# Clearing the sort buffers in pieces, loading x by groups and weights in order of use, with new engine orders

### What does this kernel compute?

```python
def reference(x, ctx, mask, g_xattn, g_ffn, Wq, Wk, Wv, P_w, U1, U2, U3, W1, W2, b2):
    # attention: softmax(q k^T / 16 + mask) v, with q from layernorm(x)
    x = x + tanh(g_xattn) * attention(layernorm(x), ctx, ctx, mask, Wq, Wk, Wv)
    # ffn on xf = layernorm(x)
    xa = xf @ P_w.T
    C1, C2, C3 = [top-3 softmax of xa @ U.T, zero elsewhere, for U in (U1, U2, U3)]
    h = gelu(sum_e C1[:, e:e+1] * (xf @ W1[e].T))       # 12 experts, 256 x 256
    y = sum_e C2[:, e:e+1] * (h @ W2[e].T) + C3 @ b2
    return x + tanh(g_ffn) * y
```

### Which lines change?

Each sort buffer (15, 19 and 16 pairs of blocks) is cleared in pieces of at most five pairs, 11 transfers instead of 3, placed between other transfers in SyncE's list; who waits for a clear waits for all its pieces. Groups 0 to 3 of x come ahead of the clears, and weight pieces stand where their product is due. ScalarE's list has the weight roundings after the attention operands, GpSimd's has the low parts later and partly behind the first scatters. The lists of all five engines and the order of the gathers (MEETS) are new; the instructions that compute are the same. The lines that only move names of constants, and the larger formula for the size of "work" (whose value stays the same), are left out here.

```diff
-G2 G3 G4 G5 G6 G7 G10 G11 G12 G13 G14 G15 G16 G17 G18 F2 F3 F4 F5 F6 G22 G23 G24 G25 G26 G27 G28 F7 F10 F11
+G2 G3 G4 G5 G6 G7 G10 G11 G12 G13 G14 G15 F2 F3 F4 F5 F6 F7 G16 G17 G18 G22 G23 G24 G25 G26 G27 G28 F10 F11
...
+    CLEAR = 5
+    CLEARS = {q: -(-n // CLEAR) for q, n in PAIRS.items()}
...
-            def cl(q):
-
-                sp.wait_ge(zeros_ready, 1)
-                sp.dma_start(sorted_in[q].rearrange("(p n) d -> p n d", p=P),
-                             zeros.rearrange("p (a d) -> p a d", a=1).to_broadcast([P, 2 * PAIRS[q], D])
+            def cl(q, part):
+
+                pairs = min(CLEAR, PAIRS[q] - part * CLEAR)
+                rows = sorted_in[q][2 * part * CLEAR * P:2 * (part * CLEAR + pairs) * P, :]
+                if part == 0:
+                    sp.wait_ge(zeros_ready, 1)
+                sp.dma_start(rows.rearrange("(p n) d -> p n d", p=P),
+                             zeros.rearrange("p (a d) -> p a d", a=1).to_broadcast([P, 2 * pairs, D])
                              ).then_inc(cleared[q], 16)
...
-            xi(0), vi(), xq(0), xq(1), wl(0), wl(1), xq(2), xi(1), cl(1), br(), xq(3), xi(2), wl(2), wl(3)
-            xi(3), cl(3), xq(4), xi(4), wl(4), wl(5), xi(5), xq(5), cl(5), wl(6), xi(6), wl(7), xq(6), xq(7)
-            wl(8), xq(8), wl(9), wl(10), xq(9), wl(11), xq(10), xq(11), xq(12), xq(13), xq(14), xq(15), xq(16)
-            xq(17), xq(18), xq(19), ld(0), ld(1), ld(2), xq(20), ld(3), xq(21), ld(4), sto(0), ld(5), sto(1)
...
+            vi(), xq(0), xi(0), xi(1), xq(1), xq(2), xi(2), xi(3), cl(1, 0), xq(3), wl(0), cl(1, 1), xq(4)
+            wl(1), cl(1, 2), xq(5), wl(2), xq(6), wl(3), cl(3, 0), xq(7), wl(4), xq(8), wl(5), br(), cl(3, 1)
+            xq(9), xq(10), cl(3, 2), cl(3, 3), xq(11), wl(6), wl(7), xq(12), cl(5, 0), xi(4), wl(8), cl(5, 1)
+            wl(9), xq(13), xi(5), cl(5, 2), xq(14), xq(15), cl(5, 3), xi(6), xq(16), xq(17), xq(18), wl(10)
+            ld(0), ld(1), ld(2), wl(11), xq(19), ld(3), xq(20), xq(21), ld(4), sto(0), ld(5), sto(1), ld(6)
...
-                    pool.wait_ge(cleared[q], 16)
+                    pool.wait_ge(cleared[q], 16 * CLEARS[q])
...
-            r1(0), wb(0), wb(1), r1(1), r1(2), wb(2), wb(3), wb(4), r2(0), wb(5), r1(3), wb(6), wb(7), wb(8)
-            wb(9), wb(10), wb(11), r2(1), r1(4), r2(2), X(2), X(3), X(4), X(5), X(6), X(7), r2(3), X(10), X(11)
...
+            r1(0), r1(1), r1(2), r1(3), wb(0), r2(0), wb(1), wb(2), wb(3), wb(4), wb(5), r2(1), wb(6), wb(7)
+            X(2), X(3), X(4), X(5), r2(2), X(6), X(7), wb(8), wb(9), wb(10), wb(11), r1(4), r2(3), r1(5), X(10)
+            X(11), X(12), X(13), X(14), X(15), X(16), X(17), X(18), meet("G", 2), meet("G", 3), meet("G", 4)
...
-                if s < H_RING:
+                if s == 0:
                     for q in SORTED:
-                        act.wait_ge(cleared[q], 16)
-                else:
+                        act.wait_ge(cleared[q], 16 * CLEARS[q])
+                elif s >= H_RING:
...
-            wh(0), ex(0), wh(1), zq(0), vq(), wh(2), pc(0), wh(3), vb(), ex(1), bg(), zq(1), pc(1), xc(0), xh(0)
-            wh(4), xc(1), wh(5), ex(2), zq(2), pc(2), ex(3), zq(3), pc(3), xc(2), wh(6), xc(3), ex(4), zq(4)
...
+            ex(0), zq(0), vq(), pc(0), vb(), wh(0), ex(1), zq(1), pc(1), xc(0), xh(0), xc(1), wh(1), ex(2)
+            zq(2), pc(2), ez(0), ex(3), zq(3), pc(3), cc(0, 0), xc(2), wh(2), xc(3), va(0), wh(3), ex(4), zq(4)
+            pc(4), ex(5), zq(5), pc(5), wh(4), xc(4), wh(5), ex(6), xc(5), zq(6), bg(), pc(6), ex(7), zq(7)
...
-            n1(0), n1(1), st(0), iv(0), n1(2), n1(3), n1(4), n1(5), n1(6), n1(7), n1(8), n1(9), st(1), iv(1)
-            x1(0), bg(), xl(0), n1(10), zc(0), n1(11), x1(1), n1(12), st(2), n1(13), zc(1), n1(14), tk(0)
...
+            n1(0), n1(1), n1(2), n1(3), n1(4), n1(5), st(0), n1(6), n1(7), iv(0), n1(8), n1(9), n1(10), n1(11)
+            n1(12), n1(13), n1(14), n1(15), n1(16), n1(17), n1(18), st(1), x1(0), iv(1), zc(0), tk(0), x1(1)
+            st(2), zc(1), xl(0), tk(1), zr(0), st(3), iv(2), so4(0), x1(2), iv(3), zc(2), x1(3), tk(2), st(4)
...
-            sc(0), vs(), pt(0), vz(), sc(1), pv(0), pt(1), pv(1), dT(0), sc(2), sc(3), pt(2), pv(2), pt(3)
-            pv(3), sc(4), sc(5), pt(4), pv(4), pt(5), pv(5), ct(0, 0), dense("m1", 0, 0), bi(0)
...
+            sc(0), vs(), pt(0), vz(), sc(1), pv(0), pt(1), pv(1), sc(2), dT(0), sc(3), pt(2), pv(2), pt(3)
+            pv(3), ct(0, 0), dense("m1", 0, 0), sc(4), dense("m1", 0, 1), sc(5), dense("m1", 0, 2), pt(4), pv(4)
...
```

More of the change, by code:

```diff
@@ L184, in gated_xattn_and_routed_ffn @@
         chosen = sb("chosen", [P, GT, 2, L], BF16)
-        work = sb("work", [P, max(2 * GT * TOPK * L, (GT + 1) // 2 * 2 * H, 2 * L * GT + 2 * L * L)], F32R)
+        work = sb("work", [P, max(2 * GT * TOPK * L, (GT + 1) // 2 * 2 * H, 2 * L * GT + 2 * L * L, KD * B * SC)], F32R)
         blocks_of = sb("blocks_of", [P, 2, L])
@@ L398, in _ @@
[L398 to L407, removed]
@@ new lines, in _ @@
+            ld(12), sto(8), ld(13), sto(9), ld(14), sto(10), xq(24), ou(0), xq(25), sto(11), sto(12), sto(13)
+            xq(26), sto(14), xq(27), xq(28), ld(15), ld(16), ld(17), xq(29), ld(18), ld(19), xq(30), sto(15)
+            ld(20), xq(31), sto(16), ld(21), ld(22), sto(17), sto(18), ld(23), ld(24), sto(19), ou(1), sto(20)
+            ld(25), sto(21), ld(26), ld(27), sto(22), sto(23), ld(28), sto(24), ld(29), sto(25), ld(30), sto(26)
+            ld(31), sto(27), ld(32), sto(28), ld(33), sto(29), ld(34), sto(30), ld(35), sto(31), ld(36), sto(32)
@@ new lines, in _ @@
+            ld(37), sto(33), ld(38), ld(39), sto(34), ou(8), sto(35), ld(40), sto(36), ld(41), sto(37), ld(42)
+            sto(38), ld(43), sto(39), ld(44), sto(40), ld(45), sto(41), ld(46), sto(42), ld(47), sto(43), ld(48)
+            sto(44), ld(49), sto(45), ld(50), sto(46), ld(51), ou(9), sto(47), ld(52), sto(48), ld(53), sto(49)
+            ld(54), sto(50), ld(55), sto(51), ld(56), ou(2), sto(52), ld(57), sto(53), ou(3), ld(58), ou(4)
+            sto(54), ld(59), ou(5), sto(55), ld(60), sto(56), ou(6), ld(61), ou(7), sto(57), ld(62), sto(58)
@@ new lines, in _ @@
+            ld(63), ou(19), sto(59), ld(64), sto(60), sto(61), sto(62), sto(63), ld(65), ld(66), ld(67), sto(64)
+            ld(68), ld(69), sto(65), ld(70), sto(66), ld(71), sto(67), ld(72), sto(68), ld(73), sto(69), ld(74)
+            sto(70), ld(75), sto(71), ld(76), ou(20), sto(72), ld(77), sto(73), ld(78), sto(74), ld(79), sto(75)
+            ld(80), sto(76), ld(81), sto(77), ld(82), sto(78), ld(83), sto(79), sto(80), ld(84), ld(85), sto(81)
+            ld(86), sto(82), ld(87), sto(83), ld(88), sto(84), ld(89), ou(21), sto(85), ld(90), sto(86), ld(91)
@@ L418, in _ @@
+            ou(10), sto(87), ld(92), ou(11), sto(88), ld(93), sto(89), ou(12), ld(94), sto(90), ou(13), ld(95)
+            ou(14), sto(91), ld(96), ou(15), sto(92), ld(97), ou(16), sto(93), ld(98), sto(94), ou(17), ld(99)
+            sto(95), ou(18), ou(29), sto(96), sto(97), sto(98), sto(99), ou(22), ou(23), ou(24), ou(30), ou(25)
+            ou(26), ou(27), ou(31), ou(28)
             sp.wait_ge(out_stored, 16 * TILES)
@@ L509, in Y @@
                     ).then_inc(sent2[s % H_RING], 16)
-            r1(0), wb(0), wb(1), r1(1), r1(2), wb(2), wb(3), wb(4), r2(0), wb(5), r1(3), wb(6), wb(7), wb(8)
-            wb(9), wb(10), wb(11), r2(1), r1(4), r2(2), X(2), X(3), X(4), X(5), X(6), X(7), r2(3), X(10), X(11)
[L513 to L520, removed]
+            r1(0), r1(1), r1(2), r1(3), wb(0), r2(0), wb(1), wb(2), wb(3), wb(4), wb(5), r2(1), wb(6), wb(7)
+            X(2), X(3), X(4), X(5), r2(2), X(6), X(7), wb(8), wb(9), wb(10), wb(11), r1(4), r2(3), r1(5), X(10)
+            X(11), X(12), X(13), X(14), X(15), X(16), X(17), X(18), meet("G", 2), meet("G", 3), meet("G", 4)
+            Y(2), meet("G", 5), Y(3), meet("G", 6), Y(4), meet("G", 7), Y(5), Y(6), r2(4), Y(7), r2(5), r1(6)
+            X(22), X(23), X(24), X(25), X(26), X(27), X(28), meet("G", 10), meet("G", 11), meet("G", 12), Y(10)
+            Y(11), Y(12), meet("G", 13), meet("G", 14), meet("G", 15), Y(13), Y(14), Y(15), meet("F", 2)
+            meet("F", 3), meet("F", 4), meet("F", 5), meet("F", 6), meet("F", 7), meet("G", 16), meet("G", 17)
+            meet("G", 18), Y(16), Y(17), Y(18), r2(6), meet("G", 22), meet("G", 23), meet("G", 24)
+            meet("G", 25), meet("G", 26), meet("G", 27), Y(22), Y(23), Y(24), meet("G", 28), Y(25), Y(26), Y(27)
+            Y(28), meet("F", 10), meet("F", 11), meet("F", 12), meet("F", 13), meet("F", 14), meet("F", 15)
             meet("F", 16), meet("F", 17), meet("F", 18), meet("F", 22), meet("F", 23), meet("F", 24)
@@ new lines, in _ @@
+            pc(7), xc(6), gd(0), xc(7), xh(1), ex(8), zq(8), ez(1), va(1), pc(8), ex(9), zq(9), wh(6), pc(9)
+            wh(7), xc(8), wh(8), ex(10), zq(10), pc(10), xc(9), cc(1, 0), wh(9), ex(11), xc(10), zq(11)
```

(125 more changed lines are left out.)

146 lines of the change are left out of this document (4 added, 142 removed).

### What did one profiled run look like?

One profiled execution on the slowest core, in us unless ns is written; L12 is line 12 of the kernel. 1 busy time (PEld: TensorE's weight loads), 2 busy tenths in 40 slices (PEclk: granted clock), 3 DMA queues, 4 the chain that ended last, 5 costly groups with the idle time before them and its releaser, 6 DMA issues.

```text
span 563.6 us, 9969 instructions
## 1 busy us (share of the span) xinstructions
PE 472.4 (84%) x2750; PEld 387.7 (69%) x2750; DVE 390.1 (69%) x1341; ACT 234.3 (42%) x522; POOL 308.3 (55%) x324
## 2 busy tenths in 40 slices
PE   5521467738698999989998999899999999999996
PEld 3311235525597988979987978888878888878664
DVE  2343478687879778776779768557856758864796
ACT  2141155313333554678635545554545433432100
POOL 3431455147104777773177777777777747720760
PEclk9855559555889999989999999999999999999999
DMA  7999943124455767888876766988878877972341
GB/s 213 350 334 375 380 150 104 29 72 150 121 156 188 238 206 237 265 268 262 242 231 209 237 221 194 296 269 251 276 261 237 259 221 218 309 262 94 111 140 39
DMA packets 102947, 122.20 MB, mean 217 GB/s; under 512 B 13928, under 2 KB 91376, under 8 KB 102896
## 3 DMA queue, kind: packets, MB, share of 16 engines
q1 hardware_dynamic: 90224, 86.94, 48.5%
q0 software_dynamic: 12672, 34.62, 19.5%
HBM read 60.71 MB, written 60.82 MB: 216 GB/s over the span
## 4 chain that ended last, share of the span: by engine, by line
PE 36%; POOL 23%; issue 14%; DVE 11%; DMA 9%; SPq 6%; ACT 2%; ACTq 0%; POOLq 0%; DVEq 0%
POOL met L497 9%; POOL sorted_in L479 8%; PE ring_ps L1114 5%; POOL sorted_in L506 5%; PE ring_ps L1116 5%; PE ring_ps L1115 5%; DMA met<-in_w_t 4%; PE prod_ps L1114 4%; PE turn_ps L1110 4%; PE prod_ps L1115 4%; PE prod_ps L1116 4%; DMA met<-sorted_out,row_at 3%; SPq L348 3%; PE att_ps L1194 3%; PE att_ps L1181 2%
## 5 line engine op out<-in xcount | busy, mean ns | idle before, releaser
L497 POOL DMA_INDIRECT met<-sorted_out,row_at x132 | 128.7, 975 | 89.3 <-issue 87.3
L1114 PE MATMUL prod_ps<-w_hi,block_hi 128*128 x400 | 123.1, 308 | 2.3 <-issue 1.8
L1115 PE MATMUL prod_ps<-w_lo,block_hi 128*128 x400 | 114.5, 286 | 0.0
L1116 PE MATMUL prod_ps<-w_hi,block_lo 128*128 x400 | 114.2, 286 | 0.0
L611 ACT ACTIVATE block_hi<-turn_ps 128x512 fp32r<-128x512 f32 x100 | 59.7, 597 | 80.6 <-PE turn_ps L1110 80.3
L479 POOL DMA_INDIRECT sorted_in<-xb,row_at x66 | 64.5, 978 | 46.7 <-issue 46.7
L619 ACT ACTIVATE blocks<-prod_ps 128x512 f32<-128x512 f32 x100 | 59.6, 596 | 62.2 <-PE prod_ps L1116 57.7
L978 DVE TENSOR_TENSOR block_lo<-turn_ps,block_hi 128x512 fp32r<-128x512 f32 x100 | 68.7, 687 | 18.5 <-ACT block_hi L611 18.0
L1114 PEld LDWEIGHTS prod_ps<-w_hi,block_hi 128*128 128x128 f32 x400 | 77.6, 194 | 5.7 <-issue 5.3
L1115 PEld LDWEIGHTS prod_ps<-w_lo,block_hi 128*128 128x128 f32 x400 | 77.9, 195 | 0.2
L1116 PEld LDWEIGHTS prod_ps<-w_hi,block_lo 128*128 128x128 f32 x400 | 77.6, 194 | 0.0
(11 more groups left out here) (168 smaller groups left out, 815.1 us busy)
## 6 DMA issues: line engine op xcount, KB each, us to landing
blocks<-sorted_in SPq DMA_DIRECT2D x100, 256.0 KB, 3.4
sorted_out<-blocks SPq DMA_DIRECT2D x100, 256.0 KB, 3.0
met<-in_w_t SPq DMA_DIRECT2D x12, 512.0 KB, 5.4
sorted_in<-hid SPq DMA_DIRECT2D x1, 4864.0 KB, 21.3
xt<-in_x_turned SPq DMA_DIRECT2D x32, 128.0 KB
sorted_in<-hid SPq DMA_DIRECT2D x1, 4096.0 KB, 18.4
out<-xb SPq DMA_DIRECT2D x32, 128.0 KB, 3.3
sorted_in<-hid SPq DMA_DIRECT2D x1, 3840.0 KB, 17.3
```

The costliest lines, as they stand in the source:

```text
L497: nc.gpsimd.indirect_dma_start(out=met[:, n, r, :], out_offset=None, in_=sorted_out[layer, q], in_offset=bass.IndirectOffsetOnAxis(ap=row_ ...
L1114: nc.tensor.matmul(dst, a_hi[:, k, :], w_hi[:, k, cols], start=k == 0, stop=False)
L1115: nc.tensor.matmul(dst, a_hi[:, k, :], w_lo[:, k, cols], start=False, stop=False)
L1116: mm = nc.tensor.matmul(dst, a_lo[:, k, :], w_hi[:, k, cols], start=False, stop=k == KD - 1)
```

### What were the times without the change?

| | before |
|---|---|
| median of 3 runs | 566.17 us (564.96 to 566.97) |
| the profiled execution's own time | 565.41 us |
| its span | 563.6 us |
| TensorE busy | 472.4 us (84%) |
| VectorE busy | 390.1 us (69%) |
| GpSimd busy | 308.3 us (55%) |
| ScalarE busy | 234.3 us (42%) |
| mean HBM traffic | 216 GB/s |

### What was predicted before the run?

The prediction took transfers to bound 30:90 (first bound on the gain 27.5 us), then VectorE, needing 39.4 us instead of 60. That 20.6 us gave 566.2 - 20.6 = 545.6, forecast as 546 us, range 533 to 561.

### What happened to the run time?

New time over old: 0.9455, so faster.

| | before | after |
|---|---|---|
| median | 565.57 us (4 runs, 562.90 to 566.97) | 534.47 us (4 runs, 531.86 to 537.04) |
| ratio | 1 | 0.9455, 95% interval 0.9397 to 0.9514 |
| the profiled execution's own time | 565.41 us | 534.59 us |
| its span | 563.6 us | 532.7 us |
| TensorE busy | 472.4 us (84%) | 466.6 us (88%) |

What follows compares the result with a forecast made beforehand.

Steps and rivals of the forecast that it cites:

- The prediction's first step: In 30:90, weight pieces land late because whole clears, up to 4.9 MB each, and weights stand ahead of x.
- the steady stretch: From 250 us on, TensorE is busy 49.02 of every 50 us, so no gain was taken there.
- The sum: Whole kernel: 566.2 us less 20.6 us gained in 30:90, nothing from the steady stretch or tail, giving 545.6 us.
- the step that failed: In 30:90, VectorE then limits: its 32.3 us of work at density 0.82 need 39.4 us instead of 60.
- The bound that was none: In 30:90, waits for weight pieces and GpSimd's subtraction, 5.62 + 5.28 + 2.35 + 14.27 = 27.5 us, as first bound on gain.
- the 15.4 us wait of TensorE for vbp: At the start, ScalarE converts weights before finishing attention operands, so TensorE waits 15.4 us for vbp.
- the cutting: In the start's transfers, each clear is cut to about 1.3 MB or less; no separate gain was given.

Runs made afterwards that it cites:

- two edits on top of the late clears: Kernel before with clears late in pieces, plus either ScalarE's vb ahead of weight roundings (552.88 us), or later second-layer weight roundings and r2 earlier on GpSimd (551.55 us).

### Why was the prediction right, and what it sized too small?

The forecast was 546 us, in a range of 533 to 561; 534.47 us were measured, 1.5 us inside the low edge. The gain was 31.1 us, half as much again as the 20.6 forecast.

**The main cause.** Whole clears of the sort buffers, 3.8 to 4.9 MB each, stood in SyncE's single queue ahead of the loads that the first tiles need. With the clears alone cut in pieces and put between and behind the weights, and every list of the computing engines as before, the kernel took 542.88 us, a ratio of 0.964 (0.958 to 0.970): 21.5 us of the whole 31.1. With the clears whole and early again, and every list of the computing engines new, it took 554.73 us. The prediction's first step, that weight pieces land late because whole clears stand ahead in the one queue, was right: the eighth of the twelve weight pieces was ready for its low part at 51.6 us instead of 75.2 with late clears alone. The other 8 to 10 us are open: the run with whole clears early was itself 9.6 us faster than the kernel before, so the new lists, or the new order of the other loads, can be worth that much, but no run puts it down to one of them, and two edits on top of the late clears made that kernel slower.

**Nothing from the steady stretch.** The prediction gave nothing to the part in which TensorE is nearly full. From the first product of a pair of blocks to the end it was 408.9 us before and 406.2 after; kernels with either set of lists lie between 405.8 and 410.2. The redrawn orders of that stretch, most of the diff by lines, are worth no more than that spread. The prediction read 49.02 of 50 us as holding from 250 us on; that is the row of 250 to 300 alone. Up to 500 us the others have 47.90 to 49.13, and the tail from 530 us on 27.29 of 34. The sum did not hang on it.

**The size: the step that failed.** The prediction expected VectorE's 32.3 us of work between 30 and 90 us to take 39.4 us instead of 60, at the density of a later stretch, 0.82, and so 20.6 us of gain. The first block product came 28.2 us earlier. What the term left out is the first 30 us, where VectorE was busy 19.46 us instead of 8.08, on the statistics of 19 tiles among them: four groups of x (not three, as the prediction says) now stand ahead of the first clear, where two stood before, and VectorE's list takes their statistics first. Between 30 and 90 us itself VectorE was busy 52.6 of 60 us, 0.88, but that is not denser work. By an estimate from the usual lengths of the same instructions, 9.7 us of it are five instructions held beside GpSimd's subtractions, as the last part shows; without them the density is 0.72, below the 0.82 taken.

**The bound that was none.** The prediction added three waits for weight pieces and a subtraction between them to 27.5 us and called this a bound on the gain; 31.1 us were gained. The sum began at 28 us. Ahead of it, in the same chain of waits, an issue stood 11.34 us behind the first whole clear. And with the late clears alone the chain still had 26.2 us of waits for weight pieces, against 25.2 before, while the time fell by 21.5 us: the waits came earlier and did not have to go.

**What was taken for a price and is none.** The prediction put the 15.4 us wait of TensorE for vbp among the costs. Its removal alone, by an edit of ScalarE's list, brought vbp from 36.1 to 21.2 us and the time from 564.3 to 565.3 us, a ratio of 1.001 (0.999 to 1.004). The sum did not contain these 15.4 us. Together with late clears the same edit took 10 us back (552.88 against 542.88 us), and the rows fit this account: the first weight rounding came later, the ring of two buffers freed later, and SyncE waited 21.1 us for it instead of 12.8.

**The pieces.** The prediction named the cutting without a price. With the clears whole, at the places of their first pieces, the changed kernel took 548.12 us instead of 534.47. This does not separate smaller transfers from the later place of the rest of each clear. A whole clear held up the sequencer that issues the queue's transfers, not only the transfers behind it: the issue that followed a whole clear stood for 6.26, 6.01 and 8.75 us in that run, and for 11.34 us in the kernel before; behind a piece of 1.3 MB a load of x once stood 3.02 us. The Trainium skill says in "DMA: Bandwidth & Descriptors", on HWDGE ordering, that each engine of a queue takes its descriptors in ring order; the landing times here fit that, as a weight piece behind a whole clear took 9.01 us in the chain against 4.5 us at the median in the changed kernel. They do not show that whole clears are needed for it: with late clears in pieces a weight piece took up to 10.03 us.

**Between the first dense product and the first block product.** The first dense product came 40.7 us earlier (79.3 to 38.6), the first block product 28.2. Part of the 40.7 can be TensorE's new list, which has this product behind four tiles instead of six. Between the two VectorE is the busiest engine, as forecast, and it lost time to GpSimd there, as the last part shows.
